# Loads of the next stage begun inside the layer norm ahead of it, and another order of the maxima in the first self attention

### What is the reference?

```python
# layer 0, self attention over 1024 tokens and 77 context rows, 8 heads of 64, cosine similarity
sim = 8.0 * einsum(l2norm(q), l2norm(k)); out = softmax(sim) @ v @ Wo; x += layer_norm(out)
# layer 0, experts choose their tokens: x += sum over the chosen of gelu(h @ W1[e]) @ W2[e]
# layers 1, 2 and 3, cross attention, 16 heads of 16: queries from layer_norm(x), keys and values from ctx (77 rows)
# layer 1: h = x + MHA(layer_norm(x)); x += layer_norm(h) + moe(layer_norm(h))   (top 2 of 8, relu)
# layer 2: x += moe(layer_norm(x))                                               (top 2 of 8, relu)
# layer 3: x += fp4_linear(silu(fp4_linear(h, w_gate)) * fp4_linear(h, w_up), w_down)
```

### Which lines change?

`layer_norm` takes a list `ahead`: objects with a method `begin`, which SyncE calls inside the layer norm's block. The tiles and semaphores of those loads belong to classes that live over the layer norm and the stage behind it (`CrossLoads`, `GateLoads`, `SplitLoads`, `OutLoads`, `NormedLoads`); each `begin` holds the loads that stood in the stage's own SyncE block, in the same order. The second weights have no block of their own any more: the gate's loads and then 8 (layer 0) or 5 (layers 1 and 2) of the 8 second weights begin in the layer norm, the other 3 in the gate's block. A gate whose weights come untransposed now copies them on VectorE into the cleared tile. In the experts the loads of the first bias and of the affine columns move from SyncE to ScalarE. In `pair_attention` the two maxima units of a step come ahead of the step's scores.

```diff
-               source=None, turned_too=True):
+               source=None, turned_too=True, ahead=()):
...
-        if gain is not None:
-            @block.sync
-            def _(sp):
+        @block.sync
+        def _(sp):
+            if gain is not None:
                 sp.dma_start(affine[:, 0, :], column(gain, DC)).then_inc(loaded, 16)
                 sp.dma_start(affine[:, 1, :], column(shift, DC)).then_inc(loaded, 16)
+            for of in ahead:
+                of.begin(sp)
...
+class CrossLoads:
+    def __init__(self, stage, wq, wk, wv, transposed, wo=None, bq=None, bk=None, bv=None, bo=None, key_mask=None,
+                 pair_mask=None, nbias=None):
...
+    def begin(self, sp):
+        for k, src in self.weights:
+            sp.dma_start(self.raw[k][:], chunked(src)).then_inc(self.loaded, 16)
+        if self.bq is not None:
+            sp.dma_start(self.bias_col[:, 0, :], column(self.bq, DC)).then_inc(self.loaded, 16)
+            sp.dma_start(self.bias_col[:, 1, :], column(self.bk, DC)).then_inc(self.loaded, 16)
+        if self.bv is not None:
+            sp.dma_start(self.v_bias[:], across(self.bv, D)).then_inc(self.loaded, 16)
+        if self.bo is not None:
+            sp.dma_start(self.o_bias[:], across(self.bo, D)).then_inc(self.loaded, 16)
...
+class GateLoads:
+    def __init__(self, stage, w, transposed, bias):
+        self.w, self.transposed, self.bias = w, transposed, bias
+        self.raw = stage.sb("gate_raw", [E, D] if transposed else [P, DC, E])
+        self.bias_sb = stage.sb("gate_bias", [P, E])
+        self.loaded = stage.sem("gate_loaded")
+        self.all = 16 if bias is None else 32
+    def begin(self, sp):
+        sp.dma_start(self.raw[:], self.w if self.transposed else chunked(self.w)).then_inc(self.loaded, 16)
+        if self.bias is not None:
+            sp.dma_start(self.bias_sb[:], across(self.bias, E)).then_inc(self.loaded, 16)
...
+def gate(nc, core, name, routing, given, kind, probs_out=None, second_weights=None):
...
-            if transposed:
-                sp.dma_start(w_raw[:], w).then_inc(loaded, 16)
-            else:
-                sp.wait_ge(w_cleared, 1)
-                sp.dma_start(w_sb[:, :, 0:E], chunked(w)).then_inc(loaded, 16)
-            if bias is not None:
-                sp.dma_start(bias_sb[:], across(bias, E)).then_inc(loaded, 16)
-            sp.wait_ge(loaded, 32 if bias is not None else 16)
+            if second_weights is not None:
+                second_weights.go_on(sp)
...
-            pe.wait_ge(loaded, 32 if bias is not None else 16)
             if transposed:
+                pe.wait_ge(given.loaded, given.all)
                 for c in range(DC):
                     done = pe.transpose(w_ps[:, c * E:(c + 1) * E], w_raw[:, c * P:(c + 1) * P],
                                         core.ident[0:E, 0:E])
                 done.then_inc(w_turned, 1)
-                pe.wait_ge(w_copied, 1)
+            pe.wait_ge(w_copied, 1)
...
             dve.memset(w_sb[:], 0.0).then_inc(w_cleared, 1)
+            dve.wait_ge(given.loaded, given.all)
+            dve.wait_ge(w_cleared, 1)
             if transposed:
                 dve.wait_ge(w_turned, 1)
-                dve.wait_ge(w_cleared, 1)
                 dve.tensor_copy(w_sb[:, :, 0:E], w_ps[:, 0:DC * E].rearrange("p (c e) -> p c e", e=E)).then_inc(w_copied, 1)
+            else:
+                dve.tensor_copy(w_sb[:, :, 0:E], w_raw[:]).then_inc(w_copied, 1)
...
-        if s in WEIGH_AT and 0 <= HALVES * g + WEIGH_AT[s] - (s == 3) * HALVES < HALVES * PAIRS:
-            work_at[t].append((WEIGH, HALVES * g + WEIGH_AT[s] - (s == 3) * HALVES))
         if t < STEPS:
             work_at[t] += left[0:2]
             left = left[2:]
+        if s in WEIGH_AT and 0 <= HALVES * g + WEIGH_AT[s] - (s == 3) * HALVES < HALVES * PAIRS:
+            work_at[t].append((WEIGH, HALVES * g + WEIGH_AT[s] - (s == 3) * HALVES))
...
             for t in range(STEPS):
+                for item in work_at[t]:
+                    if item[0] == PEAK:
+                        share(item)
                 score(t)
                 for item in work_at[t]:
-                    share(item)
+                    if item[0] != PEAK:
+                        share(item)
                 if t:
                     value(t - 1)
...
+class SplitLoads:
+    def __init__(self, stage, w_qkv, b_qkv):
+        self.w_qkv, self.b_qkv = w_qkv, b_qkv
+        self.w, self.bias = stage.sb("w", [P, DC, 3 * D]), stage.sb("bias", [P, 3 * D // P])
+        self.v_bias = stage.sb("v_bias", [P, D])
+        self.loaded = stage.sem("loaded")
+    def begin(self, sp):
+        sp.dma_start(self.w[:], chunked(self.w_qkv)).then_inc(self.loaded, 16)
+        sp.dma_start(self.bias[:], column(self.b_qkv, 3 * D // P)).then_inc(self.loaded, 16)
+        sp.dma_start(self.v_bias[:], across(self.b_qkv[2 * D:3 * D], D)).then_inc(self.loaded, 16)
+class OutLoads:
+    def __init__(self, stage, wo, bo):
+        self.wo, self.bo = wo, bo
+        self.w_out, self.out_bias = stage.sb("w_out", [P, DC, D]), stage.sb("out_bias", [P, D])
+        self.out_loaded = stage.sem("out_loaded")
+    def begin(self, sp):
+        sp.dma_start(self.w_out[:], chunked(self.wo)).then_inc(self.out_loaded, 16)
+        sp.dma_start(self.out_bias[:], across(self.bo, D)).then_inc(self.out_loaded, 16)
...
-    def __init__(self, stage, F):
+    def __init__(self, stage, F, w2, in_norm):
         self.sb = stage.sb("w2", [P, E, F // P, D])
         self.loaded = stage.sem("w2_loaded")
-    def begin(self, nc, name, w2):
-        with Stage(nc, name) as st:
-            block = st.block()
-            @block.sync
-            def _(sp):
-                for e in range(E):
-                    sp.dma_start(self.sb[:, e, :, :], w2[e].rearrange("(c p) d -> p c d", p=P)).then_inc(self.loaded, 16)
+        self.w2, self.in_norm = w2, in_norm
+    def load(self, sp, experts):
+        for e in experts:
+            sp.dma_start(self.sb[:, e, :, :], self.w2[e].rearrange("(c p) d -> p c d", p=P)).then_inc(self.loaded, 16)
+    def begin(self, sp):
+        self.load(sp, range(0, self.in_norm))
+    def go_on(self, sp):
+        self.load(sp, range(self.in_norm, E))
...
-            if affine is not None:
-                for x in range(2):
-                    sp.dma_start(columns[:, x, :], column(affine[x], DC)).then_inc(const_loaded, 16)
             if has_bias:
-                sp.dma_start(b1_raw[:], b1).then_inc(b1_out, 16)
                 sp.wait_ge(b1_copied, 1)
                 sp.dma_start(b1_dram.rearrange("e p f -> p e f"), b1_all[:]).then_inc(b1_out, 16)
...
+            if has_bias:
+                act.dma_start(b1_raw[:], b1).then_inc(b1_out, 16)
+            if affine is not None:
+                for x in range(2):
+                    act.dma_start(columns[:, x, :], column(affine[x], DC)).then_inc(const_loaded, 16)
             if has_bias:
...
+                with Stage(nc, "in0") as early:
+                    given = NormedLoads(early, spec, a["ctx_1024"], a["L0_xattn_ln_x_w"], a["L0_xattn_ln_x_b"],
+                                        a["L0_xattn_Wq"], a["L0_xattn_Wkv"], a["L0_xattn_q_scale"],
+                                        a["L0_xattn_k_scale"], a["mask_BxS2_bk0"], wv)
+                    layer_norm(nc, core, "ln0x", second_eps=LN_EPS, gain=a["L0_xattn_ln_l_w"],
+                               shift=a["L0_xattn_ln_l_b"], ahead=[given])
+                    project_normed(nc, core, "qkv0", spec, given, qT, kT, q16, k16, mask_bias, ctxT)
...
-                second = SecondWeights(moe, 2 * D)
-                second.begin(nc, "w2of0", a["L0_ffn_W2"])
-                layer_norm(nc, core, "ln0f", rows_out=rows)
+                second = SecondWeights(moe, 2 * D, a["L0_ffn_W2"], E)
+                given = GateLoads(moe, a["L0_ffn_Wg"], False, None)
+                layer_norm(nc, core, "ln0f", rows_out=rows, ahead=[given, second])
...
-            layer_norm(nc, core, "ln1x")
-            cross_attention(nc, core, "x1", a["L1_xattn_Wq"], a["L1_xattn_Wk"], a["L1_xattn_Wv"], False,
-                            wo=a["L1_xattn_Wo"], bq=a["L1_xattn_bq"], bk=a["L1_xattn_bk"], bv=a["L1_xattn_bv"],
-                            bo=a["L1_xattn_bo"], key_mask=a["mask_BxS2_bf0"])
+            with Stage(nc, "x1in") as early:
+                given = CrossLoads(early, a["L1_xattn_Wq"], a["L1_xattn_Wk"], a["L1_xattn_Wv"], False,
+                                   wo=a["L1_xattn_Wo"], bq=a["L1_xattn_bq"], bk=a["L1_xattn_bk"], bv=a["L1_xattn_bv"],
+                                   bo=a["L1_xattn_bo"], key_mask=a["mask_BxS2_bf0"])
+                layer_norm(nc, core, "ln1x", ahead=[given])
+                cross_attention(nc, core, "x1", given)
...
-                second = SecondWeights(keep, 4 * D)
-                second.begin(nc, "w2of1", a["L1_ffn_W2"])
```

(153 more changed lines are left out.)

107 lines of the change are left out of this document (28 added, 79 removed).

### Where does the old version spend its time?

The page is one execution under the profiler, slowest core; times in us unless marked ns, Lnnn a source line. Parts: engine busy times, 40 slices in busy tenths (PEclk is TensorE's granted clock), DMA queues, the critical chain, the costliest instruction groups (busy, mean ns, idle before and its releaser), DMA issues. The chain is left out here.

```text
span 2773.8 us, 36374 instructions
## 1 busy us (share of the span) xinstructions
PE 2197.8 (79%) x12198; PEld 1298.8 (47%) x12199; DVE 1285.1 (46%) x2559; ACT 1088.8 (39%) x2189; POOL 650.5 (23%) x569
## 2 busy tenths in 40 slices
PE   4899999961958865999998279994954999858687
PEld 2433333241943431333334179993334999823354
DVE  4654444146035448678861410004443350154895
ACT  2524444420423511567675144442522444425111
POOL 0238888821420050000000022220001222110011
PEclk8989999985977985799999589997986999978798
DMA  1000000021620035223320466662035666410000
GB/s 62 1 5 9 13 13 13 21 69 48 211 84 1 1 135 61 31 32 50 44 32 6 153 203 204 196 201 88 3 122 175 197 203 198 136 42 1 0 1 31
DMA packets 141630, 214.34 MB, mean 77 GB/s; under 512 B 39600, under 2 KB 97644, under 8 KB 141500
## 3 DMA queue, kind: packets, MB, share of 16 engines
q1 hardware_dynamic: 131804, 186.17, 24.6%
q0 software_dynamic: 9696, 26.49, 2.5%
HBM read 182.00 MB, written 30.15 MB: 76 GB/s over the span
## 5 line engine op out<-in xcount | busy, mean ns | idle before, releaser
L2873 PE MATMUL experts_up_ps<-experts_rowT,experts_w 128*128 128x128 f32 x2864 | 341.0, 277 | 0.0
L1805 DVE TENSOR_REDUCE heads_part_max<-heads_shared_ps 128x2 f32<-128x1024 f32 x256 | 300.1, 1221 | 85.4 <-PE heads_shared_ps L1722 85.4
L1789 ACT ACTIVATE heads_probs<-heads_score_ps 128x512 f32<-128x512 f32 x512 | 266.4, 602 | 186.3 <-PE heads_score_ps L1744 186.3
L2873 PEld LDWEIGHTS experts_up_ps<-experts_rowT,experts_w 128*128 128x128 f32 x2864 | 333.0, 194 | 0.2
L1323 POOL TENSOR_TENSOR core_xT<-core_xT,heads_probs 128x1024 f32<-128x1024 f32 (+1 forms) x112 | 264.5, 2362 | 32.4 <-ACT heads_probs L1492 20.4
L3028 DVE TENSOR_TENSOR experts_y<-experts_down_ps,experts_b_now 128x256 f32<-128x256 f32 x78 | 33.1, 425 | 498.0 <-PE experts_down_ps L2883 497.9
L2936 ACT ACTIVATE experts_hT<-experts_up_ps,experts_b_now 128x128 f32<-128x128 f32 x624 | 223.1, 368 | 47.5 <-PE experts_up_ps L2873 10.4
L1531 DVE TENSOR_REDUCE heads_part_max<-heads_shared_ps 128x1 f32<-128x512 f32 x256 | 164.6, 686 | 153.3 <-PE heads_shared_ps L1365 153.2
L1744 PE MATMUL heads_score_ps<-heads_q,heads_k 66*128 66x512 f32 x512 | 195.4, 468 | 30.2 <-ACT heads_probs L1789 26.0
L2822 POOL DMA_INDIRECT y_dram<-experts_y,experts_index x101 | 99.4, 984 | 455.8 <-DVE experts_y L3028 411.1
L1492 ACT ACTIVATE heads_probs<-heads_score_ps 128x1024 f32<-128x1024 f32 x128 | 131.1, 1024 | 186.7 <-PE heads_score_ps L1392 173.0
(11 more groups left out here) (541 smaller groups left out, 3208.0 us busy)
## 6 DMA issues: line engine op xcount, KB each, us to landing
experts_w<-in_L_ffn_W SPq DMA_DIRECT2D x39, 1024.0 KB, 5.2
experts_w<-in_L_ffn_w SPq DMA_DIRECT2D x39, 1024.0 KB, 5.2
experts_w<-in_L_ffn_W SPq DMA_DIRECT2D x23, 512.0 KB
experts_w<-y_dram SPq DMA_DIRECT2D x20, 512.0 KB, 4.9
experts_b_now<-in_L_ffn_b SPq DMA_DIRECT2D x78, 128.0 KB, 2.9
heads_q<-l_queries SPq DMA_DIRECT2D x32, 256.0 KB, 12.2
heads_k<-l_keys SPq DMA_DIRECT2D x32, 256.0 KB, 13.8
l1f_w<-in_L_ffn_W SPq DMA_DIRECT2D x8, 1024.0 KB, 11.8
```

The source lines that it names most:

```text
L1789: act.activation(probs[:, t % SLOTS_OF_PROBS, r, :], score_ps[:, i % RING, :], ACT.Exp, scale=SC).then_inc(exp_done, 1)
L1805: dve.tensor_reduce(part_max[:, g % 2, 2 * pair:2 * pair + 2, s, x], two, AX.X, ALU.max).then_inc(shared_read, 1)
L2873: done = pe.matmul(up_ps[:, f % 4, 0:SLOT], w1_sb[:, u, c, f * P:(f + 1) * P], rowT[:, u % 2, c, :], start=(c == 0), stop=(c == DC - 1))
```

### What were the times without the change?

| what | value |
|---|---|
| time, median of 3 runs (lowest to highest) | 2773.51 us (2765.41 to 2776.91) |
| the profiled execution's own time, and its span | 2775.61 us, 2773.8 us |
| PE (TensorE matmul) busy | 2197.8 us, 79% of the span |
| DVE (VectorE) busy | 1285.1 us, 46% |
| ACT (ScalarE) busy | 1088.8 us, 39% |
| POOL (GpSimd) busy | 650.5 us, 23% |
| DMA, mean | 77 GB/s, 214.34 MB in all |
| mean granted clock of TensorE | 0.884 of full speed |
| loads of a cross attention, from issue to landing, median | 2.8 to 4.0 us |
| 1 MB of second weights, from issue to landing, median | 11.8 us |

### What was predicted before the run?

The prediction took waits for loads at stage borders, one behind the other, as what the change removes: 88 us, less 6 us taken back. 2773.5 - 82 gives about 2691 us, expected range 2668 to 2716.

### Faster or slower?

Run time went down by 3.0%.

The changed kernel took 2689.95 us (median of 4 runs, 2677.05 to 2695.88) against 2771.32 us of the kernel before in the same comparison (2765.41 to 2776.91). The ratio is 0.970, 95% interval 0.9659 to 0.9742: faster by 81.4 us. The profiled execution took 2695.88 us, its span is 2694.1 us; TensorE was busy 2201.1 us (2197.8 before) at a mean granted clock of 0.887 (0.884 before). It is the slowest of the four runs; the fastest, 2677.05 us, had a mean granted clock of 0.896.

The account below looks back on a forecast made before the run.

Parts of the forecast that it names:

- what goes there goes from the time: At the borders between stages, waits for loads lie one behind the other, so removing them shortens the time: 88 us.
- The second weights: Blocks only issuing second weights: some 18 us each from two layer norms' waits, 36 together, and about 7 in layer 0.
- The waits for short loads: Borders: first projections 11.5 us, cross attentions 7.5, about 6 and 4.5, split projections 5, output 3.5, three gates 7 together.
- What those waits had hidden: At the borders, 6 us taken back for set-up work a wait hid, VectorE copies, and transfers running beside a norm.
- The order of the maxima: In the stage where TensorE is nearly always busy, moving the maxima was given 0 us, within 10 either way.
- The way to the other side: Reordered units make TensorE wait 0.8 us in each of 144 steps, 115 us, ending near 2806; slower by over 0.5%: 0.02.

### Why was the prediction right, and what cancelled in it?

The prediction was 2691 us; the measured time is 2689.95. The main cause is the one it named: engines stood at the borders between stages until loads had been issued and had landed, and those waits lay on the path one behind the other. At the largest, VectorE's wait ahead of each of the two layer norms behind 8 MB of second weights fell from 19.0 to 0.6 and 0.5 us. But the step "what goes there goes from the time" held in full only for the second weights; of what went at the borders of the short loads, about half came back in the stages behind. The sum of 82 us came out right because two terms were mis-sized by 14 us each, in opposite directions, and that they cancel is luck.

**The second weights: right.** I took 36 us for the two blocks of layers 1 and 2 that only issue second weights, and 7 for that of layer 0. Against the kernel with the new order of the maxima alone, the kernel that also begins the second weights in the norms, with all short loads in their stages, had the stretches around these three blocks shorter by 7.2, 18.9 and 18.4 us, 44.4 together, and the time by 49.5 us (2771.2 to 2721.8). The wait row of an engine that stands in front of a block that only issues is the price of that block.

**The waits for short loads: right as waits.** I took 11.5 us for the first projections, 7.5, 6 and 4.5 for the three cross attentions, 5 for the split projections, 3.5 for the output and 7 for the gates, 45 us. The traces show 11.9, 7.4, 6.1, 5.2, 6.2, 3.5 and 6.7, 47 us. For the first projections and the first cross attention the sum went from the start of issue to the landing of the last load; the others were sized after these by their fewer loads, and all came within 1.3 us.

**What those waits had hidden: mis-sized.** I took back 6 us for set-up work, copies and transfers beside a norm. The kernel with the short loads back in their stages, all else as changed, was at a ratio of 0.9792 to the kernel before (interval 0.9755 to 0.9829) where the full change is at 0.970: the short loads brought about 25 us of their 47 (both intervals together leave 10 to 41). Three losses, 20 us together, each read from one execution of a kernel, were found in the traces. In the first cross attention GpSimd's clearing of a tile, 7.1 us, had run during the wait; now it meets VectorE's eight small mask instructions, which took 9.50 us instead of 2.55 and made TensorE wait 6.5 us; the stage behind the border became 4.3 us longer. With the clearing held back those eight took 2.10 us, but TensorE then waited 5.3 us behind the later clearing, and the stage came down by 0.9 us only: that the clearing is the whole of the 4.3 us is argued. The Trainium skill, SBUF — State Buffer, section "SBUF: two separate sides", says that a VectorE instruction in a two-port mode and a GpSimd instruction take a shared pair of ports under an exclusive lock, and that the one that comes second is blocked for the whole instruction of the other. The trace agrees: the first of the eight began 0.2 us behind the clearing and alone took 7.04 us, to 0.1 us past the clearing's end (791.85 against 791.75 us); with the clearing held back it took 0.23 us. Whether these instructions run in such a mode no run shows.

In the second cross attention TensorE ran at a granted clock of 0.90 instead of 0.98 to 0.99, and the stage took 117.6 us instead of 110.5. It had started at once at the full clock, 2.4 GHz, and fell to 1.2 GHz for some 24 us after it had been busy for more than 20. Where TensorE stood for 7.5 us or more ahead of the stage, four kernels of five kept the full clock after the first microseconds; one, with the loads of this stage alone put back, had a shorter fall (115.1 us). Held 7.7 us longer by work of GpSimd, with the loads early, TensorE kept its clock, and the stage with the wait took 132.95 us against 132.47 without. So a wait of 6 to 8 us there was worth 0 to 4 us. The Trainium skill, TensorE: Matmul & The Clock Gate, section "What's actually happening", has the slow clock as the state of an idle array and activity as what releases it. The first part agrees (four transposes took 1.06 us behind the pause and 0.60 without it); by that rule alone the stage without a pause would have stayed fast, and here the measurement decides: it was the busy engine that fell.

The third loss is the clock too. From its first scores to its output's first matmul, the second self attention took 409.2, 401.6 and 408.2 us in the three kernels with short loads in their stages, of which about 3.5 us are the output's load, and 413.6, 410.4, 409.0 and 413.6 in the four with early ones. Means of 402.8 without the load and 411.7 are 9 us apart. The stage begins at 1.2 GHz in all seven, but the full clock comes later in the four: over the first 100 us from the first scores the granted clock was 0.77, 0.89 and 0.79 in the three, and 0.66, 0.71, 0.73 and 0.66 in the four, in the same order. Without the load the lengths follow it one by one, from 398.1 us at 0.89 to 413.6 at 0.66. What makes the full clock come later was not tested; that the shorter waits ahead of the stage do is argued from these seven traces only.

**The order of the maxima: mis-sized.** I gave it 0, within 10 us either way, because TensorE was nearly always busy there and its weight loads waited only 18.0 us for the maxima. Alone on the kernel before it brought 13.9 us in the stage, and a ratio of 0.9966 (0.9941 to 0.9991, 2.5 to 16.4 us). TensorE's busy time in the stage fell from 402.2 to 388.4 us at nearly the same clock (0.98 and 0.99). A busy engine still has the gaps between groups of matmuls inside its busy time: the maxima's two matmuls held the next group for 0.31 us ahead of the values and for 0.04 ahead of the scores; the two groups behind them took back 0.18 of that, and a step went from 2.51 to 2.42 us, 13 us in 144 steps. The wait that I priced grew to 75.1 us while the stage became shorter; it stands on the weight loads, which run beside matmuls. Why the two groups overlap in one order and not in the other was not tested.

Stage by stage that is 44.4 us for the second weights, 47 for the short loads and 13.9 for the order, less 4.3, 7.1 and 9 for what came back: 85 us, against 81.4 measured.

**The way to the other side** that I named was a wait of 0.8 us for the maxima in each of the 144 steps of that attention, 115 us. The waits of the weight loads rose by 57 us (18.0 to 75.1), and none of it reached the time: the stage became shorter.

### What carries over to other kernels?

Where a block begins with loads and its engines wait, issue them in the block ahead; the wait that ends the idle time, and issue plus landing where it isn't listed, price the border well. Then look at what the wait had hidden: set-up work that now runs beside the first useful instructions (put it ahead too, or where no other engine's first instruction is held up by it), and the clock of the stage behind, since a pause removed in front of a long busy stretch can come back as a slower clock. And the order of short matmul groups is worth trying even where an engine is busy all the time, for the spacing of their starts, not for its waits.

### What was unexpected of the hardware?

- TensorE, busy 26.7 of 30 us from the start of a stage, went from a granted clock of 1.00 to 0.50 within it; with 7.7 us of pause ahead it began at 0.83 and then stayed at 1.00.
- VectorE's write of single rows of 154 elements stood still while GpSimd cleared 128 x 8448 elements: 9.50 us for eight instructions that take 2.10 us without it, 7.04 of them in the first alone.
- TensorE stood at half clock for the first 69 us from the second self attention's first scores in the changed kernel though it was busy all that time; over the first 100 us the granted clock was 0.66, where it was 0.89 with the order of the maxima alone.
- Two bf16 matmuls of 64 rows start 0.04 us ahead of the f32 pair that follows them, where the same two held the next group for 0.31 us when that group was the matmuls of the values; over a whole step that is 2.42 us against 2.51.
